# Five groups of step numbers moved in the schedule of an EMA and routed-FFN kernel

## The edit

Only numbers in two step tables change. In the sorted phases the transposes of the new state of blocks 0 and 1 (`P`) go from steps 42 and 44 to 43 and 45 of TensorE; the first scan of the EMA goes from step 22 to 24 of VectorE; the first part of the job counting (`pairs`) goes from step 22 to 20 of VectorE, while its second part stays at 22; and the matmul that numbers the jobs (`order`) goes from step 21 to 22 of TensorE. In the last phase the transposes of blocks 0 to 2, their copies or additions on VectorE (`P add`) and their stores on GpSimd (`finish`) come two steps sooner; for the two halves of block 3 (`Q`) the first transpose comes one step sooner (53), and the copy and store of the first half go from step 57, which is behind the last job, to step 55, which is the last step of it.

```diff
 SORTED = {
-    "P": (42, 44, 51, 53), "P copy": (46, 48, 53, 57), "P split": (44, 46, 49, 55),
+    "P": (43, 45, 51, 53), "P copy": (46, 48, 53, 57), "P split": (44, 46, 49, 55),
     "P logits": (46, 51, 54, 57), "I": (46, 52, 55, 59), "I copy": (49, 55, 59, 62),
-    "I split": (47, 56, 59, 63), "G": 49, "G copy": 52, "ema": (22, 25, 27, 30, 34, 36), "ema tanh": 36,
+    "I split": (47, 56, 59, 63), "G": 49, "G copy": 52, "ema": (24, 25, 27, 30, 34, 36), "ema tanh": 36,
     "A": 39, "A add": 41, "gates": (7, 8, 8, 10), "tanh": 13, "weights": 15, "count": 16, "ranks": 15,
-    "places": (17, 18), "pairs": (22, 22), "order": 21, "pick": 27, "jobs": 31, "table": 35,
+    "places": (17, 18), "pairs": (20, 22), "order": 22, "pick": 27, "jobs": 31, "table": 35,
...
 LAST_PHASE = {
-    "P": (38, 41, 47), "P add": (41, 44, 50), "finish": (42, 45, 51), "idents": 1,
-    "gather": (8, 10, 25, 27, 29, 30, 31, 32, 33, 34, 35, 36), "Q": (54, 55), "Q add": (57, 58),
-    "Q finish": (57, 58)}
+    "P": (36, 39, 45), "P add": (39, 42, 48), "finish": (40, 43, 49), "idents": 1,
+    "gather": (8, 10, 25, 27, 29, 30, 31, 32, 33, 34, 35, 36), "Q": (53, 55), "Q add": (55, 58),
+    "Q finish": (55, 58)}
```

## What the kernel has to compute

```python
B, S, H, F, E, R, TOPK = (4, 256, 128, 512, 4, 4, 2)      # x itself has the shape (8, 512, 128)
cur = x
for r in range(R):
    flat = cur.reshape(-1, h)
    logits = flat @ Wg[r] + bg[r]
    vals, idx = jax.lax.top_k(logits, TOPK)
    w = jax.nn.softmax(vals, axis=-1)
    cw = jnp.sum(jax.nn.one_hot(idx, E, dtype=flat.dtype) * w[..., None], axis=1)
    hmid = jax.nn.gelu(jnp.einsum('nh,ehf->enf', flat, W1) + b1[:, None, :])
    y = jnp.einsum('enf,efh->enh', hmid, W2) + b2[:, None, :]
    out = jnp.einsum('ne,enh->nh', cw, y)
    cur = cur + out.reshape(b, s, h)
...
xn = _layernorm(x, axis=-1)
x = x + _L0_attn_ref(xn, ...) + _L0_ffn_ref(xn, ...)
```

## Where the time went without the edit

| | before |
|---|---|
| time, median of 3 runs (lowest to highest) | 652.43 us (650.33 to 654.02) |
| the profiled execution: its time, its span | 654.49 us, 652.7 us |
| mean granted TensorE clock of that execution | 0.975 of full speed |
| PE (TensorE matmul) busy | 603.8 us, 93% |
| ACT (ScalarE) busy | 510.9 us, 78% |
| DVE (VectorE) busy | 471.7 us, 72% |
| POOL (GpSimd) busy | 391.6 us, 60% |

### Profiler output for the unedited kernel

How to read it: one execution, slowest core, us unless ns; L and a number is a source line. 1 busy time by engine, 2 the same in 40 slices (tenths; PEclk the granted TensorE clock), 3 DMA queues, 4 the chain that set the end, 5 groups by cost and what they waited for, 6 DMA issues and landing times.

```text
span 652.7 us, 11206 instructions
## 1 busy us (share of the span) xinstructions
PE 603.8 (93%) x3317; PEld 500.8 (77%) x3317; DVE 471.7 (72%) x1079; ACT 510.9 (78%) x982; POOL 391.6 (60%) x393
## 2 busy tenths in 40 slices
PE   8899999999999999999999999999999879997691
PEld 7678887877878887888878787888888768786580
DVE  6997855699867997578856986588757766774381
ACT  4888787887887888888977888788888668796580
POOL 5665577344865378446863487437844664877155
PEclk9989999999999999999999999999999989999596
DMA  8310033657966697677956696669758777899531
GB/s 226 100 44 23 6 112 113 237 198 260 353 220 223 261 332 264 207 289 278 368 198 236 265 347 241 226 260 295 292 195 300 260 245 262 230 294 343 216 70 37
DMA packets 64746, 145.67 MB, mean 223 GB/s; under 512 B 8567, under 2 KB 33838, under 8 KB 60206
## 3 DMA queue, kind: packets, MB, share of 16 engines
q1 hardware_dynamic: 56788, 134.12, 58.4%
q0 software_dynamic: 7424, 10.56, 6.2%
q10 hardware_dynamic: 474, 0.28, 0.2%
HBM read 36.11 MB, written 12.09 MB: 74 GB/s over the span
## 4 chain that ended last, share of the span: by engine, by line
PE 51%; POOL 19%; DVE 11%; issue 9%; ACT 5%; another core or an unknown queue 2%; POOLq 1%; DMA 1%; SPq 0%; DVEq 0%; ACTq 0%
POOL sorted_rows L841 10%; PE y L1546 8%; PE z L1526 7%; PE y L1547 7%; PE y L1548 7%; PE z L1529 7%; PE z L1532 7%; PE spare L1448 5%; POOL state L827 5%; DVE h_lo L1345 3%; POOL out_dram L862 3%; ACT z L994 2%; PE misc L1470 2%; ACT h_hi L997 2%
## 5 line engine op out<-in xcount | busy, mean ns | idle before, releaser
L1345 DVE TENSOR_TENSOR h_lo<-z,h_hi 128x512 fp32r<-128x512 f32 (+1 forms) x432 | 251.0, 592 | 94.4 <-ACT h_hi L997 69.3
L994 ACT ACTIVATE z<-z,w_job 128x512 f32<-128x512 f32 (+1 forms) x368 | 213.4, 580 | 79.1 <-PE z L1532 63.7
L997 ACT CAST h_hi<-z 128x512 fp32r<-128x512 f32 (+1 forms) x432 | 221.8, 513 | 13.7
L827 POOL TENSOR_TENSOR state<-state,weighted 128x512 f32<-128x512 f32 (+1 forms) x90 | 104.9, 1165 | 108.0 <-DVE weighted L1266 107.0
L1546 PE MATMUL y<-h_hi,w_job 128*128 128x512 f32 (+1 forms) x368 | 133.6, 363 | 18.8 <-DVE h_lo L1345 13.2
L841 POOL DMA_INDIRECT sorted_rows<-rows,position_i x112 | 122.2, 1091 | 36.3 <-issue 20.3
L1526 PE MATMUL z<-cur_hi,w_job 128*128 128x512 f32 (+2 forms) x368 | 137.8, 374 | 0.2 <-issue 0.2
L1547 PE MATMUL y<-h_lo,w_job 128*128 128x512 f32 (+1 forms) x368 | 129.3, 351 | 0.0
L1529 PE MATMUL z<-cur_lo,w_job 128*128 128x512 f32 (+2 forms) x368 | 129.2, 351 | 0.0
L1548 PE MATMUL y<-h_hi,w_job 128*128 128x512 f32 (+1 forms) x368 | 129.1, 351 | 0.0
L1532 PE MATMUL z<-cur_hi,w_job 128*128 128x512 f32 (+2 forms) x368 | 129.0, 351 | 0.0
(11 more groups left out here) (164 smaller groups left out, 785.0 us busy)
## 6 DMA issues: line engine op xcount, KB each, us to landing
w_job<-w_all SPq DMA_DIRECT2D x35, 1026.5 KB
w_job<-w_all SPq DMA_DIRECT2D x57, 514.5 KB
w_job<-w_all SPq DMA_DIRECT2D x57, 512.0 KB
gate_bc<-gate_rows SPq DMA_DIRECT2D x71, 256.0 KB
rows<-sorted_rows SPq DMA_DIRECT2D x28, 266.0 KB, 3.1
gate_bc<-gate_rows SPq DMA_DIRECT2D x37, 128.0 KB
x_tok<-in_L_attn_x_dram SPq DMA_DIRECT2D x8, 256.0 KB, 5.8
out_dram<-x_tok SPq DMA_DIRECT2D x8, 256.0 KB, 6.0
```

The source lines that it names most:

```text
L827: pool.tensor_tensor(state[job.g][:, cols_at], before, weighted[:, j % TR, 0:job.n], ALU.add).then_inc(added, 1)
L994: nc.scalar.activation(zs, zs, ACT.Gelu_apprx_tanh, bias=bias).then_inc(gelu_done, 1)
L997: nc.scalar.copy(h_hi[:, s % ZR, 0:job.n], zs).then_inc(hi_act, 1)
L1345: dve.tensor_tensor(h_lo[:, s % ZR, 0:job.n], zs, hs.bitcast(F32), ALU.subtract).then_inc(lo_done, 1)
```

## A guess before measuring

TensorE was taken to set the pace in the sorted phases, GpSimd's row stores the end. Gains of 4.5, 2 and 2.2 us sum to 8.7, less 2 leaves 6.7: 645.7 us, range 641.5 to 650.5.

## Measured

Run time went up by 1.2%.

The changed kernel takes 660.07 us (median of 10 runs, 657.03 to 668.18), the kernel before 652.58 us on the same chip: a ratio of 1.0117, 95% interval 1.0088 to 1.0145. It is slower by about 7.6 us. The profiled execution after took 660.99 us, with a span of 659.3 us.

The account below looks back on a forecast made before the run.

Parts of the forecast that it names:

- Transposes a step later, 4.5 us: Sorted phases: TensorE's 5.9 us of waits before transposes of state GpSimd is still adding would mostly go, gaining 4.5 us.
- Job numbering without its wait, 2 us: Sorted phases: the numbering's waits for VectorE's counting, 1.6 and 1.6 us, would shrink with the new steps, gaining 2 us.
- Moving the scan, counted as nothing: Sorted phases: moving the scan from the counting may ease some of 14.7 us of h_lo waits; no gain counted.
- The last phase, 2.2 us: Last phase: the last half-block's two stores would start near 642.9 instead of 645.08, gaining 2.2 us.
- Two microseconds off for ScalarE and VectorE: Deduction of 2 us from the gains: both engines meet the later transposes with little slack and may hold h_lo up.
- The way to a slower time that the forecast named: Six phases: ScalarE's copy wait delays gelus, costing TensorE 1.5 us more than saved in each; near 656 us; slower had 0.05.

## Afterwards

### Why the prediction was wrong

The forecast was 645.7 us, faster by about 7 us; the kernel became slower by 1.2% (interval 0.9 to 1.45%).

**The main cause.** While GpSimd issues its row scatters one behind the other, ScalarE gets z (the product that TensorE makes for the gelu of a step) one to several microseconds after TensorE's record of it ends, and the loop of TensorE, ScalarE and VectorE stands still for most of that time. In five of the six phases of the kernel before that have this EMA scan at step 22, the z of step 25 escaped by a coincidence. VectorE's scan began 0.1 us ahead of the third scatter, which then took 1.88 us instead of 0.96, and TensorE's record of that z ended 0.83 us behind this scatter's start. The change ends both: the scan, two steps later, no longer holds that scatter up, and TensorE, without its pause ahead of the numbering, comes 0.9 us sooner. The gelu of step 25 then begins 1.7 to 2.0 us behind TensorE's record, in place of 0.2 us. Over phases 1 to 6 the late z (the idle time of ScalarE ahead of a gelu whose z had ended in TensorE's record, where it is over 0.25 us) rose from 9.0 to 25.1 us, 16 us, against about 9.5 us gained at other steps.

It is shown from both sides. With nothing changed but a reduction of 0.29 us ahead of that scan, the third scatter was under way first, the kernel before took 691.9 us instead of 655.5, and the late z rose by 35.4 us. With the scatters held back in the changed kernel, the z of step 25 was taken after 0.14 us, and the late z appeared ten steps later, with the scatters; the kernel as a whole took 696.5 us. Wherever TensorE came at its old place, the z of step 25 was on time in all ten phases in which the third scatter was held up by 0.9 us, and 0.9 to 3.8 us late in all fourteen in which it was not. With the counting and numbering alone moved, the scatter was still held up, by 0.65 us, and z was 1.8 to 2.0 us late in phases 1 to 5: there TensorE comes sooner and the hold-up is shorter, and no run parts the two.

**Point by point.**

- *Transposes a step later, 4.5 us.* Not shown. The waits for state fell from 5.9 to 1.6 us, and steps 43 to 46 gained about 1.1 us in each of five phases. But with the scan alone moved, and the transposes at their old steps, the waits fell to 1.5 us and the same steps gained as much: TensorE had lost more than that at the steps before, and the state was there in time. Where those steps lost nothing, in the run with the last phase alone changed, 4.6 us of the waits stayed. No run moved the transposes alone. In phase 6 steps 43 to 46 lost 1.0 us, with a wait of TensorE for h_lo of 0.77 us; the copy of VectorE there stayed at step 43 and now meets a transpose of the same step, which fits but was not tested.
- *Job numbering without its wait, 2 us.* The wait went (3.2 us to none), and step 22 gained 0.88 us a phase. But it was not a gain of the kernel: with this part alone the time was 1.0033 of before (0.9999 to 1.0067). The step that failed is to count a removed wait of TensorE as time gained; TensorE came 0.9 us sooner to a z that then arrived 1.8 to 2.0 us late.
- *Moving the scan, counted as nothing.* This step failed most. The forecast asked only what the scan does to h_lo on its own engine, and not what it does to GpSimd beside it. With the scan alone moved the kernel took 676.2 us, 2.55% more than before (1.75 to 3.35%). With the scan put back and the rest of the change kept it took 660.0 us, still 0.66% more than before (0.32 to 0.99%), so the scan is not the only trigger.
- *The last phase, 2.2 us.* The stores did end sooner: behind TensorE's last `down` matmul the program took 4.4 us less. But the steps of the phase took 3.5 us more, and with this part alone the time was 0.9986 of before (0.9949 to 1.0023): no difference. The earlier stores run during steps 50 to 52, where z was late by 4.8 us in all, and the train then waited for the last block (5.98 us in the changed kernel).
- *Two microseconds off for ScalarE and VectorE.* The allowance was for h_lo behind the later transposes; what came was another wait, z at the gelus, 16 us more of it. The way to a slower time that the forecast named was also another one. It put the wait at ScalarE's copies behind the later transposes, steps 46 and on; the loss lies in steps 25 to 37. Its price does not come out of its own terms either: 1.5 us more than is saved, in six phases, is 9 us, so near 661 us (659 with the 2.2 us of the last phase taken off) and not 656.

The rows for it were in the trace before: phase 6 has the late z (2.32 us of idle ScalarE at step 25, 3.57 at step 28) and a scatter of 0.96 us where the other phases have 1.88. A comparison of equal phases would have pointed to something in five of them that the sixth lacks.

How the scan holds the scatter up: the Trainium skill, page "SBUF — State Buffer", section "SBUF: two separate sides", says that VectorE and GpSimd share a pair of ports, that a VectorE operation with two inputs in SBUF holds them against a GpSimd operation that reads SBUF, and that the one that starts first keeps them while the other waits. The trace agrees when the scan is first: the scatter takes 1.88 us in place of 0.96. In all eight traces a scatter that started within 0.7 us of a scan's start ended 0.76 to 0.80 us behind the scan's end. When the scatter is first, the trace does not agree: the scan, 0.12 us behind it, took 1.20 us, and 1.21 where it had been first.

**What stays open.** Why z comes late while scatters run is not shown. TensorE's records of the z in question end in time, with ends that the profile models, and the next update of z's semaphore in the trace comes when ScalarE starts. In phase 6 before, three of these updates lie within 0.2 us (527.68 to 527.86), closer together than TensorE computes three z. That suggests that the completions are reported late rather than computed late, but only suggests it. It is not bound to the scatters alone: in the last phase of the kernel before, which has neither these scatters nor this scan, z is late by 9.8 us at steps 32 to 35, behind a row of gathers of GpSimd that began at 595.37. No run here had these row DMAs taken away altogether. How many in a row it takes is open too: with the scatters held back a z was on time behind four of them, and after the change one was late behind two.

### What to carry to other kernels

A wait at the engine that sets the pace may keep the engines in a lucky order; ahead of removing it, ask what starts 0.1 us earlier or later on engines that share something. Compare equal phases of one trace: where one of them is some microseconds longer, the difference may be a mechanism that a small shift can bring to all of them. That a wait is gone after a change does not show that the part aimed at it removed it: here it went as well where that part was left out. And read idle time of a consumer whose producer's record has long ended as a cost of its own: it stands in no engine's busy time, and here it grew by more than the change gained elsewhere.

### What the runs showed of the hardware that was not expected

- A reduction of 0.29 us on VectorE, in six places, cost 36 us (5.7%, interval 5.3 to 6.1%).
- A row scatter of GpSimd took 1.88 us when a scan of 1.21 us on VectorE had begun 0.10 us ahead of it, and 0.96 us when it had itself begun 0.12 us ahead of the scan.
- With the scatters held back, ScalarE got a z 6.9 us after the end of TensorE's record of it in phase 4, and 9.2 us after it in phase 6 (566.71 to 575.91), in stretches with scatters issued every 1.26 to 1.34 us for the most part.
